# Attention scores in three products of high and low parts, on half-height tiles, without stacked q and k

**Profiler page.** How to read it: one execution, slowest core, us unless ns; L and a number is a source line. 1 busy time by engine, 2 the same in 40 slices (tenths; PEclk the granted TensorE clock), 3 DMA queues, 4 the chain that set the end, 5 groups by cost and what they waited for, 6 DMA issues and landing times. The chain is left out here.

```text
span 1769.7 us, 42926 instructions
## 1 busy us (share of the span) xinstructions
PE 1538.5 (87%) x13201; PEld 1217.0 (69%) x13201; DVE 1271.2 (72%) x3517; ACT 1019.4 (58%) x1873; POOL 910.3 (51%) x1013
## 2 busy tenths in 40 slices
PE   7999999977777777999936788888779999999998
PEld 6888888864545444666615677777667777777776
DVE  3999999976565662554426798998766878777775
ACT  3777777754545543333304677777656565656564
POOL 4444444426767672121137677776135555555554
PEclk9999999999999998999967999999889999999999
DMA  2433333445666556887844666666510101010100
GB/s 77 102 99 96 95 95 95 124 150 189 208 205 208 200 188 228 236 249 228 241 118 116 171 199 185 192 202 182 160 47 19 36 19 36 18 36 18 36 12 24
DMA packets 192017, 227.33 MB, mean 128 GB/s; under 512 B 22432, under 2 KB 138784, under 8 KB 191776
## 3 DMA queue, kind: packets, MB, share of 16 engines
q1 hardware_dynamic: 179616, 200.75, 38.3%
q0 software_dynamic: 12288, 25.19, 5.0%
HBM read 121.78 MB, written 87.29 MB: 118 GB/s over the span
## 5 line engine op out<-in xcount | busy, mean ns | idle before, releaser
L1598 POOL TENSOR_TENSOR ff_hl<-probs,ff_hh 128x512 fp32r<-128x512 f32 x128 | 166.6, 1302 | 197.6 <-ACT ff_hh L1302 197.6
L927 POOL DMA_INDIRECT parts<-paged,slot_now x192 | 186.1, 969 | 66.5 <-issue 53.3
L2162 POOL DMA_INDIRECT sorted<-s_xn,s_posu x192 | 186.1, 969 | 64.2 <-issue 56.8
L624 ACT ACTIVATE probs<-probs 128x1024 f32<-128x1024 f32 x128 | 137.3, 1072 | 112.1 <-DVE probs L785 105.1
L464 PE MATMUL bank<-qk,wd 128*128 128x256 f32 x768 | 144.0, 311 | 44.7 <-DVE qk L747 34.3
L490 PE MATMUL bank<-kst,qst 128*128 128x256 f32 x1024 | 164.7, 304 | 7.9 <-DVE probs L785 5.1
L1296 ACT ACTIVATE probs<-bank 128x512 f32<-128x512 f32 x176 | 105.1, 597 | 89.7 <-PE bank L1168 86.5
L464 PEld LDWEIGHTS bank<-qk,wd 128*128 128x128 f32 x768 | 106.3, 195 | 67.5 <-issue 41.4
L490 PEld LDWEIGHTS bank<-kst,qst 128*128 128x128 f32 x1024 | 140.6, 195 | 16.7 <-issue 9.4
L503 PE MATMUL bank<-ident,probs 128*128 128x128 f32 x1024 | 136.6, 277 | 12.7 <-ACT probs L624 11.8
L631 ACT COPY probsT<-bank 128x512 f32<-128x512 f32 x256 | 138.5, 597 | 9.6 <-PE bank L503 5.0
(11 more groups left out here) (275 smaller groups left out, 4292.2 us busy)
## 6 DMA issues: line engine op xcount, KB each, us to landing
kst<-kstage SPq DMA_DIRECT2D x128, 128.0 KB
vals<-vst SPq DMA_DIRECT2D x32, 512.0 KB, 3.5
keys<-kstage SPq DMA_DIRECT2D x32, 512.0 KB, 2.6
kst<-keys SPq DMA_DIRECT2D x128, 128.0 KB
vst<-vals SPq DMA_DIRECT2D x32, 512.0 KB
p_w<-in_wpage SPq DMA_DIRECT2D x62, 257.5 KB, 3.6
paged<-p_y SPq DMA_DIRECT2D x62, 256.0 KB, 3.7
s_xn<-sorted SPq DMA_DIRECT2D x47, 256.0 KB, 3.4
```

The source lines that it names most:

```text
L624: nc.scalar.activation(mem.probs[:, t, :], mem.probs[:, t, :], ACT.Exp).then_inc(exp_done, 1)
L927: nc.gpsimd.indirect_dma_start(out=mem.parts[:, h.u, t, k, :], out_offset=None, in_=dram["paged"], in_offset=bass.IndirectOffsetOnAxis(ap= ...
L1598: nc.gpsimd.tensor_tensor(hl[b % LAG], hid[:, n], hh[b % LAG].bitcast(F32), ALU.subtract).then_inc(h_lo, 1)
L2162: nc.gpsimd.indirect_dma_start(out=dram["sorted"], in_=xn[:, g % RING, t, :], in_offset=None, out_offset=bass.IndirectOffsetOnAxis(ap=posu ...
```

**Timings so far.**

| what | value |
|---|---|
| median of three runs | 1771.03 us |
| the profiled execution's own time | 1771.53 us |
| its span in the profile | 1769.7 us |
| mean granted TensorE clock | 0.969 |
| TensorE matmul busy | 1538.5 us (87%) |
| TensorE weight load busy | 1217.0 us (69%) |
| VectorE busy | 1271.2 us (72%) |
| ScalarE busy | 1019.4 us (58%) |
| GpSimd busy | 910.3 us (51%) |
| `kst<-kstage`, `kst<-keys` DMAs | 128 each, 128 KB each |
| `keys<-kstage` DMAs | 32, 512 KB each |

**Task.**

```python
# layer 0 (layer 1: biases on q, k, v, scale 1/sqrt(8), no relative bias)
q = shape(layernorm(x) @ wq)          # [B, 16 heads, 64, 8]
k = shape(ctx @ wk)
v = shape(ctx @ wv)
scores = einsum('bhtd,bhsd->bhts', q, k) + bias
weights = softmax(scores)
attn = einsum('bhts,bhsd->bhtd', weights, v)
x = x + attn.reshape(B, T, D) @ wo
x = x + ffn(layernorm(x))
```

**Change tried.** q and k are no longer stacked. The score is a sum of three products: high q by high k, high q by low k, low q by high k; low by low is dropped. Channels are ordered anew, so that the eight channels of eight heads fill 64 rows; a matmul contracts over 64 rows of one half of the array, rows 0 to 63 for heads 0 to 7 into one PSUM bank and rows 64 to 127 for heads 8 to 15 into the other, with 128 columns of weights and 512 moving columns. The high and low parts of q go straight from the projection's PSUM into `qst`, those of k into `kstage`, which is doubled; k is spread by 8 DMAs of 16 rows. `second_keys` loses its stacking too, and stores half as much. In layer 0 all four shifts of a group are on GpSimd (two before). The waits of `score` on VectorE are for a whole tile. The order of the pieces in a step is new on all engines.

```diff
-        self.qk = sb("qk", [P, 2, 2 * AN], F32R)
-        self.kstage = sb("kstage", [P, HJ, AN], F32R)
-        self.qst = sb("qst", [P, 2, HJ * AT, 2, P], F32R)
-        self.kst = sb("kst", [P, 2, HQ, HJ, AN], F32R)
+        self.kstage = sb("kstage", [P, 2, 2, AN], F32R)
+        self.qst = sb("qst", [P, 2, 2, 2 * AT, 2, S], F32R)
+        self.kst = sb("kst", [P, 2, HH, 2, AN], F32R)
...
+PASSES = ((0, 0), (0, 1), (1, 0))
...
-            for half in range(2):
-                at_least(pe, shifted if layer else scores_read, g.times(2 * AT, 2 * t - 1 + half - layer * AT * AG))
-                for j in range(half * HJ // 2, (half + 1) * HJ // 2):
-                    for b in range(2):
-                        last = nc.tensor.matmul(scores[:, j * 256:(j + 1) * 256], mem.qst[:, g.u, j * AT + t, b, :],
-                                                mem.kst[:, g.u, :, j, t * P + b * S:t * P + (b + 1) * S],
-                                                start=(b == 0), stop=(b == 1))
-                last.then_inc(scores_done, 1)
+            at_least(pe, shifted if layer else scores_read, g.times(2 * AT, 2 * t))
+            for n, (qp, kp) in enumerate(PASSES):
+                for b in range(2):
+                    first = (2 * t + b) * P - b * S
+                    for r in range(2):
+                        rows = slice(S * r, S * r + S)
+                        done_r = nc.tensor.matmul(scores[:, r * 512:(r + 1) * 512],
+                                                  mem.qst[rows, g.u, qp].rearrange("p m k s -> p (m k s)")[:, first:first + P],
+                                                  mem.kst[rows, g.u, :, kp, t * P + b * S:t * P + (b + 1) * S],
+                                                  start=(n == 0 and b == 0), stop=(n == len(PASSES) - 1 and b == 1))
+                        if n == len(PASSES) - 1 and b == 1:
+                            done_r.then_inc(scores_done, 1)
...
         def step(g):                      # tensor
+            if exists(g):
+                score(g, 0)
+            if exists(g + -1):
+                values(g + -1, 0)
+            if exists(g + -2):
+                transpose_o(g + -2)
             if exists(g + 1):
                 project_qk(g + 1)
-            if exists(g):
-                score(g, 0)
+            if exists(g + 1) and not layer:
+                project_v(g + 1)
             if exists(g + -2):
-                transpose_o(g + -2)
+                project_o(g + -2)
             if exists(g + -1):
                 transpose_probs(g + -1, 1)
-            if exists(g + 1):
-                stack(g + 1, 2 * layer)
-            if exists(g + -2):
-                project_o(g + -2)
-            if exists(g + 1) and not layer:
-                project_v(g + 1)
-                stack(g + 1, 1)
+            if exists(g):
+                score(g, 1)
             if exists(g + -1):
                 values(g + -1, 1)
-            if exists(g + 1) and not layer:
-                stack(g + 1, 2)
-            if exists(g):
-                score(g, 1)
+            if exists(g + 2):
+                transposes(g + 2)
             if exists(g):
                 transpose_probs(g, 0)
-            if exists(g + 1):
-                stack(g + 1, 3)
-            if exists(g + 2):
-                transposes(g + 2)
             if exists(g + -1):
                 back_o(g + -1)
-            if exists(g):
-                values(g, 0)
...
         def step(g):                      # gpsimd, layer 0
-            if exists(g + 2) and not layer:
-                ln_scales(g + 2)
-                normalise(g + 2)
+            if exists(g + -1) and not layer:
+                shift(g + -1, 1, 0)
+                shift(g + -1, 1, 1)
             if exists(g) and not layer:
                 shift(g, 0, 0)
-                shift(g, 1, 0)
+                shift(g, 0, 1)
+            if exists(g + 3) and not layer:
+                ln_scales(g + 3)
+                normalise(g + 3)
...
-        if what in ("stack0", "stack1"):  # second_keys, tensor
...
-                    last = nc.tensor.matmul(key_bank[:, jj * AN:(jj + 1) * AN], mem.stack[:, 1, part, 2 * n + jj, :],
-                                            hi_lo[:, part, :], start=(part == 0), stop=(part == 1))
...
-        if what in ("stage0", "stage1"):  # second_keys, scalar
...
-            nc.scalar.copy(mem.kstage[:, 2 * n:2 * n + 2, :].rearrange("p j t -> p (j t)"), key_bank[:, :]).then_inc(staged, 1)
```

More of the change, by code:

```diff
@@ L19 @@
 H, DH = 16, 8
-HQ, HJ = 4, 4
-NC = 4
+HH = H // 2
+PASSES = ((0, 0), (0, 1), (1, 0))
 TOK = B * S
@@ L35 @@
 NB = (15, 11)
-NSTACK = 16
+NSTAGE = 16
 NCOMB = (15, 11)
@@ L143, in __init__ @@
         self.wu = [sb(f"wu{i}", [P, nb, P], F32R) for i in range(2)]
-        self.wd = [sb(f"wd{i}", [P, (nb, NSTACK)[i], P], F32R) for i in range(2)]
-        self.stack = self.wd[1][:, 0:4 * HJ, :].rearrange("p (i c j) m -> p i c j m", i=2, c=2)
+        self.wd = [sb(f"wd{i}", [P, nb, P], F32R) for i in range(2)]
         self.sel = sb("sel", [ROWS, NCOMB[1], P], F32R)
@@ L245, in attention @@
     scores, pT_ps, o_ps, tp_v, qk_ps, tail = mem.banks
-    WEIGHTS = (5, 5 + 4 + 3)[layer]
+    WEIGHTS = (4, 4 + 4 + 3)[layer]
     KEYS_MADE = layer * AG
@@ L251, in attention @@
     ot = out_dram.rearrange("(g t p) d -> p g t d", t=AT, p=P)
-    keys, vals = (dram[n].rearrange("(g p) n -> p g n", p=P) for n in ("keys", "vals"))
+    vals = dram["vals"].rearrange("(g p) n -> p g n", p=P)
+    keys = dram["keys"].rearrange("(g q h) n -> h q g n", q=2 * DH, h=HH)
     def image_of(ap, turn):
@@ L258, in image_of, with keys_of @@
         return ap[:, bass.ds(g, 1), :].rearrange("p a n -> p (a n)")
-    def stacks(h, n):
-        return h.times(2, (AT + 2) * AG + n) if layer else h.times(4, n)
+    def keys_of(hh, turn):
+        g = turn.times(1, -layer * AG)
+        if isinstance(g, int):
+            return keys[hh][:, g, :]
+        return keys[hh][:, bass.ds(g, 1), :].rearrange("q a n -> q (a n)")
     def group_of(ap, turn):
@@ L341, in spread_keys @@
             if not layer:
-                at_least(sp, k_staged, h.times(2, 2))
+                at_least(sp, k_lo, h.times(1, 1))
                 stand_alone(sp, mem)
@@ L345, in spread_keys @@
             stand_alone(sp, mem)
-            for h4 in range(HQ):
-                rows = slice(32 * h4, 32 * h4 + 32)
+            for hh in range(HH):
+                to = mem.kst[hh::HH, h.u, hh].bitcast(F32).rearrange("q c t -> q (c t)")
                 if layer:
[L349 to L353, removed]
+                    sp.dma_start(to, keys_of(hh, h)).then_inc(k_spread[h.u], 16)
+                else:
+                    sp.dma_start(to, mem.kstage[hh::HH, h.u].bitcast(F32).rearrange("q c t -> q (c t)"))\
+                        .then_inc(k_spread[h.u], 16)
         def load_values(h):
@@ L400, in step @@
         def step(g):
[L401 to L404, removed]
+            if exists(g + 4) and not layer:
+                load_x(g + 4)
+            if exists(g + 3) and not layer:
+                load_ctx(g + 3)
             if exists(g + 3) and layer:
@@ L439, in project_qk @@
             at_least(pe, xcT_ready, h.times(1, 1))
-            at_least(pe, q_placed, h.times(2))
+            at_least(pe, q_lo, h.times(1))
+            if not layer:
+                at_least(pe, k_lo, h.times(1))
             if layer:
@@ L447, in project_qk @@
                 .then_inc(qk_done, 1)
[L449 to L466, removed]
         def project_v(h):
@@ L482, in score @@
                 pe.wait_ge(once["bias_ready"], 1)
-            at_least(pe, q_placed, g.times(2, 2))
-            at_least(pe, k_spread[g.u], g.loads(HQ))
-            for half in range(2):
-                at_least(pe, shifted if layer else scores_read, g.times(2 * AT, 2 * t - 1 + half - layer * AT * AG))
-                for j in range(half * HJ // 2, (half + 1) * HJ // 2):
-                    for b in range(2):
-                        last = nc.tensor.matmul(scores[:, j * 256:(j + 1) * 256], mem.qst[:, g.u, j * AT + t, b, :],
-                                                mem.kst[:, g.u, :, j, t * P + b * S:t * P + (b + 1) * S],
-                                                start=(b == 0), stop=(b == 1))
-                last.then_inc(scores_done, 1)
+            at_least(pe, q_hi, g.times(1, 1))
+            at_least(pe, q_lo, g.times(1, 1))
+            at_least(pe, k_spread[g.u], g.loads(HH))
+            at_least(pe, shifted if layer else scores_read, g.times(2 * AT, 2 * t))
[10 more added lines that the diff above has]
+                            done_r.then_inc(scores_done, 1)
         def transpose_probs(g, t):
@@ L596, in copy_xcT, with high_queries, high_keys @@
             nc.scalar.copy(mem.xcT[:], tp_v[:]).then_inc(xcT_ready, 1)
-        def split_high(h):
+        def high_queries(h):
             at_least(act, qk_done, h.times(1, 1 + KEYS_MADE))
```

(140 more changed lines are left out.)

43 lines of the change are left out of this document (8 added, 35 removed).

**Effect.** Slower: a run takes 12.3% more time than it did.

The changed kernel takes 1986.97 us (median of four runs, 1984.45 to 1991.65) against 1770.05 us before: a ratio of 1.1232, with a 95% interval of 1.1206 to 1.1258. It is slower by 217 us. The profiled execution has a span of 1985.1 us and a mean granted clock of 0.915 (0.969 before).

The account below looks back on a forecast made before the run. It took TensorE to bound layer 0's attention and VectorE to set layer 1, with nothing full in the sort. 1771 less 55 (layer 0), 20 (sort) and 3 (layer 1) gave 1693 us, between 1650 and 1740.

Parts of the forecast that it names:

- The two halves of the array work at the same time: Score matmuls: if both halves work together, 12 pairs take 2.5 us by columns, estimated 3.3 us with weight loads.
- Layer 0 falls to 8.8 us a group, since TensorE loses 2 us: Layer 0's attention: TensorE, the bound, falls 2 us a group; period 8.8 us instead of 10.5, about 55 us over 32 groups.
- GpSimd's extra work fits beside: Layer 0's attention: VectorE loses two shifts of 1.05 us, and GpSimd's added work fits within the 8.8 us period.
- Layer 1: whole-tile waits and less TensorE work cancel, 3 us gained: Layer 1: VectorE sets it, its work unchanged; less TensorE and ScalarE work cancels against whole-tile waits; 3 us gained.
- The sort gains 20 us: Sort: 8 stacking matmuls and two ScalarE copies per key group go, counted below full price, 20 us over 16 steps.
- The way to the other side: Array halves run in turn: layer 0 gains almost nothing, layer 1 loses about 40 us, 1785 us; slower by over 0.3%: 0.09.

**Why the prediction was wrong.**

The main cause, 159 of the 217 us, is the spread of the keys in layer 1, the DMAs that bring them into block form. The change issues it as eight DMAs of 16 rows instead of four of 32, and puts VectorE's sum of the expert parts behind the softmax work of the first tile, so that the sync engine, which stores that sum before it issues the spread, starts the spread late. Scores, softmax, sum, store, eight issues and scores again close into a loop of 16.4 us, where a group had taken 10.5. With the spread issued ahead of the store, and nothing else changed, the kernel took 1827.9 us instead of 1987.0, and layer 1's scores 345.3 us instead of 504.2 (336.0 before). With four of the eight spreads left out in the slow order, so that half of the keys stay zero, they took 399.9. VectorE's sum was not moved back alone; that its new place matters is read from the timelines and not shown by a run.

- **The two halves of the array work at the same time** was the condition of the forecast, and it held. Twelve score matmuls of 64 rows and 512 columns take 1.66 us in the timeline, a pair 0.28 us. In layer 1's experts, before the change, full-height matmuls of 512 columns started every 0.23 us (13 starts from 1404.06 to 1406.85 us), so a pair takes far less than two of them. The scores cost 3.3 us a group, as estimated. The Trainium skill says of this, in "TensorEngine Tiling (Array Packing)", section Key Properties, that tiles can load weights and multiply in parallel; the trace agrees by these numbers.
- **Layer 0 falls to 8.8 us a group, since TensorE loses 2 us** failed twice. First, the 2 us were mis-sized: they are a difference of the lines' own busy times, which overlap their neighbours', and all of TensorE's busy time fell only from 10.5 to 10.1 us a group. Even in the run in which neither loop below holds layer 0, TensorE is busy 151.7 of 160 us, 10.1 a group, and layer 0 takes 335.3 us, 5 less than before; no run came near 8.8 us a group. Second, TensorE was no longer full: its share fell from 158.2 to 131.1 us of 160 and the group rose from 10.6 to 12.3 us, +53 us instead of -55 (340.1 to 393.1). The step took the busiest engine's work for the period and read the new order of the pieces as neutral. Two loops of about equal length had formed. One runs from the scores over bias and maxima, the low parts and eight issues (4.94 us) back to the scores. The other runs from the maxima over two GpSimd shifts, the exponential, transposes, the second score and the values to VectorE's wait for a free value buffer, and back to the maxima. With the first opened alone (the projection of the next group first in the step) layer 0 took 387.5 us, with the second opened alone (v written to a tile that nothing reads) 399.0, with both 335.3.
- **GpSimd's extra work fits beside** was half right. With the projection first, half the shifts put back on VectorE, as before the change, took layer 0 from 387.5 to 372.8 us, 15 of its 53.
- **The spread of the keys did not appear in the sum at all,** though its bytes were halved and its DMAs doubled. This is the step that cost most. In the kernel before, with nothing changed but each of the four DMAs split in two, the time rose to 1861.6 us, layer 0 alone by 59. The old order had the spread's issues end 2.6 us before the scores that needed them (311.7 and 314.3 us in the timeline). The last transfer has to land in that time, which took 1.8 us in the changed kernel's layer 1, and so there was no room for the 2.5 us that four more issues took (4.96 us for eight, 2.42 for four).
- **Layer 1: whole-tile waits and less TensorE work cancel, 3 us gained** was right about what it named, within 12 us: with the spread out of the way layer 1 is 9 us over before, and its scores wait for VectorE's shifts. It failed by what it left out, the late spread with its 159 us.
- **Layer 1's clock.** The forecast left TensorE's clock as it was. In the slow loop TensorE idles over 5 us in each step; right after it the granted clock is 0.50, and over the stage 0.81 to 0.82. Twelve score matmuls then take 2.93 us instead of 1.66. With the spread issued ahead of the store the clock of the stage is 0.98, so it is a consequence of the loop, with a price of about 1.3 us a group in these scores.
- **The sort gains 20 us** was mis-sized: the whole stretch from the last score of layer 0 to the first of layer 1 shortened by 4.3 us (568.8 to 564.5).
- **The way to the other side** that was named, halves of the array that run one after the other (1785 us), was not the way it went. The loss came from the sync engine's queue, which the prediction never priced.

With three moves of order (the spread ahead of the store, and in layer 0 the projection first and the values ahead of the second score) the changed kernel takes 1803.9 us, 2.0% over before. By the first and last scores layer 0 has 27 us of that and layer 1 has 8. What it would take to keep layer 0's 335 us with v in its place, a third value buffer or another place for `place_values`, was not tried.

**What to carry to other kernels.**

When a change re-tiles data that DMAs spread, count the DMAs and not only the bytes, multiply by the issue time that the rows of the same queue show, and find in the timeline how long before its reader each of them ends. When it also reorders in-order engines, follow each new order round once: what does each piece wait for, and which piece of the same step is behind that. Several such loops can be about equally long, as here, and then opening one of them gains next to nothing; only opening both does. And price a removed matmul by what the engine's whole busy time would lose: the busy times of its lines overlap.

**What the runs showed of the hardware.**

Issue time on the sync engine did not follow size. SBUF to SBUF, 16 rows took 589 ns to issue (median, at 32 and at 64 KB) and 32 rows of 128 KB 585. From HBM to SBUF 32 neighbouring rows took 333 ns, 16 neighbouring rows 320, but 16 rows that go to partitions eight apart, with half the bytes, took 496. Eight of the latter, with what stands between them, filled 5.3 us for 256 KB in all. Under "DMA: Bandwidth & Descriptors", section "Issuing engines are not separate DMA queues", the Trainium skill calls the time to start a DMA usually small relative to the DMA itself. For one of these DMAs that holds in part: 0.50 us of issue, and 1.8 us from the end of the last issue to the scores that wait for it. But the eight are issued one after the other, and their 5.3 us are three times that.
